# Attention by pairs of batches, with nine filler matmuls between scores and graph, in an attention, graph and LSTM kernel

**Trace summary.** How to read it: one execution, slowest core, us unless ns; L and a number is a source line. 1 busy time by engine, 2 the same in 40 slices (tenths; PEclk the granted TensorE clock), 3 DMA queues, 4 the chain that set the end, 5 groups by cost and what they waited for, 6 DMA issues and landing times.

```text
span 85.8 us, 1560 instructions; the slowest of 8 cores (83.9 to 85.8 us)
## 1 busy us (share of the span) xinstructions
PE 75.3 (88%) x570; PEld 65.0 (76%) x570; DVE 56.8 (66%) x171; ACT 52.5 (61%) x135; POOL 21.6 (25%) x43
## 2 busy tenths in 40 slices
PE   2968997959987998999999999999999969999900
PEld 1313556845977998989979989999999959999800
DVE  2009984999499699992285565676566675775670
ACT  2401238249573741566797959776977758877730
POOL 6505199800000028060005050000000398200030
PEclk9999999999999999999999999999999999999995
DMA  0969993000000000000000000000000002200001
GB/s 0 160 222 273 273 243 152 8 0 4 0 0 0 0 8 0 0 0 0 0 4 0 0 0 8 0 0 0 0 0 0 8 0 92 92 0 0 0 25 37
DMA packets 1884, 3.44 MB, mean 40 GB/s; under 512 B 339, under 2 KB 1494, under 8 KB 1750
## 3 DMA queue, kind: packets, MB, share of 16 engines
q1 hardware_dynamic: 1590, 3.03, 13.1%
q10 hardware_dynamic: 288, 0.33, 1.1%
HBM read 2.84 MB, written 0.52 MB: 39 GB/s over the span
## 4 chain that ended last, share of the span: by engine, by line
PE 48%; DVE 25%; ACT 11%; DMA 6%; POOL 5%; issue 2%
PE ps L574 12%; PE ps L641 10%; DMA X<-x_in 6%; PE ps L471 4%; POOL rstd L302 3%; ACT tanh_c L399 3%; DVE stats L731 3%; PE ps L587 3%; DVE prob L786 3%; DVE rmax L784 3%; PE ps L593 3%; PE ps L588 3%; ACT prob L375 2%; PE ps L559 2%; DVE xn L755 2%; PE ps L551 2%
## 5 line engine op out<-in xcount | busy, mean ns | idle before, releaser
L574 PE MATMUL ps<-H,W_lstm 128*128 128x128 f32 (+2 forms) x116 | 18.2, 301 | 0.8 <-DVE H L846 0.8
L574 PEld LDWEIGHTS ps<-H,W_lstm 128*128 128x128 f32 x116 | 15.9, 191 | 1.5 <-DVE H L846 1.0
L641 PE MATMUL ps<-h,W_lstm 128*128 128x128 f32 (+2 forms) x96 | 15.4, 304 | 0.0
L641 PEld LDWEIGHTS ps<-h,W_lstm 128*128 128x128 f32 x96 | 13.5, 191 | 0.3
L399 ACT ACTIVATE tanh_c<-cell 128x256 f32<-128x256 f32 (+2 forms) x22 | 7.9, 357 | 6.9 <-DVE cell L838 4.2
L302 POOL TENSOR_TENSOR rstd<-veps,minus_half 128x2 f32<-128x2 f32 x8 | 5.9, 758 | 23.2 <-DVE veps L744 23.2
L393 ACT ACTIVATE gate_i<-ps,half_bias 128x256 f32<-128x256 f32 (+2 forms) x22 | 8.9, 407 | 2.4 <-PE ps L641 1.3
L393 ACT ACTIVATE gate_o<-ps,half_bias 128x256 f32<-128x256 f32 (+2 forms) x22 | 9.3, 421 | 0.0
L393 ACT ACTIVATE gate_g<-ps,bias 128x256 f32<-128x256 f32 (+2 forms) x22 | 9.0, 409 | 0.0
L653 PE MATMUL ps<-warm_bf 128*128 128x512 bf16 x20 | 6.7, 492 | 2.2 <-DVE ones L859 1.6
L339 POOL TENSOR_SCALAR prob<-H 128x128 f32<-128x128 f32 x7 | 2.3, 324 | 25.4 <-DVE H L846 25.4
(11 more groups left out here) (97 smaller groups left out, 148.2 us busy)
## 6 DMA issues: line engine op xcount, KB each, us to landing
W_lstm<-WihT_in SPq DMA_DIRECT2D x1, 1024.0 KB, 8.0
W_lstm<-WhhT_in SPq DMA_DIRECT2D x1, 768.0 KB, 10.3
out<-prob SPq DMA_DIRECT2D x2, 192.0 KB, 1.9
X<-x_in SPq DMA_DIRECT2D x1, 256.0 KB, 6.2
wqkv<-W_qkv_in ACTq DMA_DIRECT2D x1, 192.0 KB, 6.0
X<-x_in ACTq DMA_DIRECT2D x1, 128.0 KB, 5.7
X<-x_in SPq DMA_DIRECT2D x1, 128.0 KB, 5.5
adj_both<-adj_in SPq DMA_DIRECT2D x1, 128.0 KB, 5.8
```

Of the source, the lines that this page charges most:

```text
L574: l = mm(as_tokens(gate_sums_of(it, gate), it), W_lstm[:, 0, it.p - 1, gate * P:(gate + 1) * P], tokens(it), start=True, stop=it.first)
L641: mm(gate_sums_of(it, gate), W_lstm[:, 1, it.p - 1, gate * P:(gate + 1) * P], before(h2, it), start=False, stop=True).then_inc(gate_sums, 1)
```

**Timings so far.**

| what | value |
|---|---|
| time, median of 3 runs | 87.61 us (87.38 to 87.84) |
| time of the profiled execution | 87.89 us |
| span of its slowest core (core 5) | 85.8 us |
| spans of the eight cores | 83.9 to 85.8 us |
| busy: TensorE matmul, weight load | 75.3 us (88%), 65.0 us (76%) |
| busy: VectorE, ScalarE, GpSimd | 56.8 us (66%), 52.5 us (61%), 21.6 us (25%) |
| granted TensorE clock, core 5 | 0.990 |

**Computes.**

```python
def reference(x, adj, W, Wg0, bg0, Wg1, bg1, Wih, Whh, bih, bhh):   # x 64 x 128 x 128, adj 128 x 128
    h = maximum(layernorm(x), 0)
    q, k, v = split_heads(h @ W)                                    # 4 heads of 32
    scores = einsum('bhid,bhjd->bhij', q, k) / sqrt(32) + where(adj == 0, -inf, 0)
    x = x + merge_heads(einsum('bhij,bhjd->bhid', softmax(scores), v))
    h = maximum(layernorm(x), 0)
    h = relu(einsum('ts,bsh->bth', adj, h @ Wg0 + bg0))
    h = relu(einsum('ts,bsh->bth', adj, h @ Wg1 + bg1))
    for p in range(1, 5):                                           # windows of p tokens
        last = lstm_last(Wih[p-1], Whh[p-1], bih[p-1], bhh[p-1], windows(h, p))
        h = h.at[:, last_token_of_each_window, :].set(last)
    return x + h
```

**Change tried.** The two halves of a group's attention are now pairs of batches, each with all four heads in two PSUM banks. The query is scaled by -1/sqrt(32) as it is read out and the mask is +1e30, so the row minimum takes the place of the maximum. Two of the four halves take the exponential straight from PSUM, in eight activations of 128 columns with the minimum as bias; the other two keep the subtraction on VectorE and one activation of 1,024 columns. The row sums come from GpSimd (three halves) or from the activation's accumulator (one half). In the product with v, v is the stationary operand (32 columns) and the transposed probabilities move; the four heads fill the four 32-row parts of one output, which is read out and transposed back. The second layer norm is applied by ScalarE, with scale and shift from GpSimd, and the copies of the adjacency are gone. The orders of all engines between the scores and the LSTM change: one read-out of the transposed probabilities and one of k go to VectorE, a subtraction (hT_lo of group 1) and the bias preparations to GpSimd, and one of the two weight splits of GpSimd comes after the attention. TensorE gets nine 128x512 bf16 matmuls whose results nobody reads: three, two, and four just ahead of the graph stage.

```diff
 CORES = 8
 GROUPS = 2
 LN_EPS = 1e-5
-MASKED = -1e30
+MASKED = 1e30
 BANK = 512
 HEADS = 4
 MAX_SKIP = 4
...
+        V_BANK = (PRE_V, S0[0])
+        FUSED, ON_GPSIMD = ((0, 1), (1, 0)), ((0, 0), (0, 1), (1, 0))
...
+            def scale_and_shift(g, half):
+                n = 2 * g + half + 1
+                at = pair_at(half)
+                pool.wait_ge(var_ready[1], n)
+                g_.tensor_scalar(veps[:, 1, g, at], mv[:, 1, g, at, 1], LN_EPS, 1.0, ALU.add, ALU.mult)\
+                    .then_inc(veps_ready[1], 1)
+                g_.tensor_scalar(neg_mean[:, g, at], mv[:, 1, g, at, 0], -1.0, 1.0, ALU.mult, ALU.mult)\
+                    .then_inc(neg_mean_ready, 1)
+                rsqrt(1, g, half)
+                pool.wait_ge(neg_mean_ready, n)
+                pool.wait_ge(rstd_ready[1], n)
+                g_.tensor_tensor(shift_2[:, g, at], neg_mean[:, g, at], rstd[:, 1, g, at], ALU.mult)\
+                    .then_inc(shift_2_ready, 1)
...
+            pool.wait_ge(lstm_w_loaded[0], 16)
+            split_w(0)
+            pool.wait_ge(hT_ready, 2)
+            g_.tensor_tensor(hT_lo[1][:], hT[1][:], hT_hi[1][:].bitcast(F32), ALU.subtract).then_inc(hT_lo_ready, 1)
...
+            def sum_rows(g, half):
+                n = ON_GPSIMD.index((g, half)) + 1
+                pool.wait_ge(exp_ready, 2 * (2 * g + half + 1))
+                g_.tensor_tensor(sum_64[:], prob[g][:, half, :, 0:N // 2], prob[g][:, half, :, N // 2:N], ALU.add)\
+                    .then_inc(sum_64_ready, 1)
+                pool.wait_ge(sum_64_ready, n)
+                g_.tensor_tensor(sum_32[:], sum_64[:, :, 0:N // 4], sum_64[:, :, N // 4:N // 2], ALU.add)\
+                    .then_inc(sum_32_ready, 1)
+                pool.wait_ge(sum_32_ready, n)
+                g_.tensor_tensor(sum_16[g][:, half], sum_32[:, :, 0:N // 8], sum_32[:, :, N // 8:N // 4], ALU.add)\
+                    .then_inc(sum_16_ready, 1)
+            sum_rows(0, 0)
+            sum_rows(0, 1)
+            scale_and_shift(0, 0)
+            sum_rows(1, 0)
+            scale_and_shift(0, 1)
+            scale_and_shift(1, 0)
+            scale_and_shift(1, 1)
+            split_w(1)
...
-            def exp(g, half):
-                act.wait_ge(shifted, 2 * g + half + 1)
-                a_.activation(half_of(prob[g], half), half_of(prob[g], half), ACT.Exp, scale=SCALE)\
-                    .then_inc(exp_ready, 1)
+                read(v_sb[g][:], ps[:, V_BANK[g], :], v_done, g + 1, v_ready)
+            def exp(g, half, bank):
+                act.wait_ge(rmin_ready, 2 * g + half + 1)
+                for c in range(bank * 2 * PB, (bank + 1) * 2 * PB):
+                    total = None if (g, half) in ON_GPSIMD else row_sum[g][:, half, c:c + 1]
+                    l = a_.activation(prob[g][:, half, c, :], pair_banks(g, half)[:, c, :], ACT.Exp,
+                                      bias=rmin[g][:, half, c:c + 1], scale=-1.0, accum_out=total)
+                l.then_inc(exp_ready, 1)
+            def exp_fused(g, half):
+                act.wait_ge(shifted, FUSED.index((g, half)) + 1)
+                a_.activation(prob[g][:, half], prob[g][:, half], ACT.Exp, scale=-1.0).then_inc(exp_ready, 2)
             def read_probT(g, half):
-                b = S0[g] + half * HALF
-                read(half_of(probT[g], half), ps[:, b:b + HALF, :], probT_done, 2 * g + half + 1, probT_ready)
+                read(probT[g][:, half], pair_banks(g, half), probT_done, 2 * g + half + 1, probT_ready[g][half])
+            def read_oT(g, half):
+                read(part(oT[g], half), oT_bank(g, half), oT_done, 2 * g + half + 1, oT_ready)
...
+            def normalize_2(g, half):
+                act.wait_ge(shift_2_ready, 2 * g + half + 1)
+                for b in pair(half):
+                    l = a_.activation(hn2[g][:, b, :], X[:, g * GB + b, :], ACT.Relu, bias=shift_2[:, g, b:b + 1],
+                                      scale=rstd[:, 1, g, b:b + 1])
+                l.then_inc(hn2_ready, 1)
...
             read_q(0)
             read_k(0)
             read_hT(1)
+            read_q(1)
             read_v(0)
-            exp(0, 0)
-            read_q(1)
-            read_k(1)
+            exp(0, 0, 0)
+            exp(0, 0, 1)
+            exp_fused(0, 1)
+            read_probT(0, 0)
+            exp_fused(1, 0)
+            read_oT(0, 0)
+            exp(1, 1, 0)
+            exp(1, 1, 1)
+            read_oT(0, 1)
+            read_probT(1, 0)
             read_v(1)
-            exp(0, 1)
-            read_probT(0, 0)
-            read_probT(0, 1)
-            exp(1, 0)
-            exp(1, 1)
-            read_probT(1, 0)
             read_probT(1, 1)
-            for stage in (graph_u1, graph_h1, graph_u2, graph_H):
-                for half in range(2):
-                    stage(0, half)
+            normalize_2(0, 0)
+            read_oT(1, 0)
+            read_oT(1, 1)
+            graph_u1(0, 0)
+            normalize_2(0, 1)
+            graph_h1(0, 0)
+            graph_u1(0, 1)
+            graph_u2(0, 0)
+            graph_h1(0, 1)
+            normalize_2(1, 0)
+            graph_H(0, 0)
+            graph_u2(0, 1)
             graph_u1(1, 0)
-            graph_u1(1, 1)
+            graph_H(0, 1)
             graph_h1(1, 0)
-            graph_h1(1, 1)
+            normalize_2(1, 1)
             act.wait_ge(bias_ready, 1)
             gates(items[0])
+            graph_u1(1, 1)
             tanh(items[0])
             gates(items[1])
+            graph_h1(1, 1)
             graph_H(1, 0)
             tanh(items[1])
             graph_H(1, 1)
...
+                if g:
+                    pe.wait_ge(oT_ready, 1)
                 for b in range(GB):
-                    l = mm(ps[:, PRE_V, b * D:(b + 1) * D], hT[g][:, b * N:(b + 1) * N], wqkv[:, 2 * D:3 * D],
+                    l = mm(ps[:, V_BANK[g], b * D:(b + 1) * D], hT[g][:, b * N:(b + 1) * N], wqkv[:, 2 * D:3 * D],
                            start=True, stop=True)
                 l.then_inc(v_done, 1)
...
-                       start=True, stop=False)
+            def put_mask(g, bank):
+                mm(batches(ps[:, S0[g] + bank, :]), ident_bf[:], mask[:].unsqueeze(1).to_broadcast([P, GB, N]),
+                   start=True, stop=False)
             def scores(g):
-                for b in range(GB):
-                    at = slice(b * N, (b + 1) * N)
+                for swap in range(2):
+                    if swap:
+                        pe.wait_ge(banks_turned, g + 1)
+                    for n in range(PB):
+                        for k in range(2):
+                            for half in range(2):
+                                h = 2 * k + (half ^ swap)
+                                rows = slice(h * HD, (h + 1) * HD)
+                                at = slice((half * PB + n) * N, (half * PB + n + 1) * N)
+                                l = mm(pair_banks(g, half)[:, h * PB + n, :], qT[g][rows, at], kT[g][rows, at],
+                                       start=False, stop=swap == 1 and n == PB - 1)
+                    l.then_inc(scores_done if swap else banks_turned, 1)
+            def transpose_prob(g, half):
+                for bank in range(2):
+                    pe.wait_ge(exp_ready, 4 * g + 2 * half + bank + 1)
...
+            def attend(g, half):
+                pe.wait_ge(probT_ready[g][half], 1)
+                for n, b in enumerate(pair(half)):
                     for h in range(HEADS):
-                        rows = slice(h * HD, (h + 1) * HD)
-                        l = mm(ps[:, S0[g] + h, at], qT[g][rows, at], kT[g][rows, at], start=False, stop=b == GB - 1)
-                l.then_inc(scores_done, 1)
-            def transpose_prob(g, half):
-                pe.wait_ge(exp_ready, 2 * g + half + 1)
-                for h in heads_of(half):
-                    l = transposed(ps[:, S0[g] + h, :], prob[g][:, h, :].rearrange("p (b n) -> p b n", b=GB))
-                l.then_inc(probT_done, 1)
-            def attend(g, half):
-                pe.wait_ge(probT_ready, 2 * g + half + 1)
-                for h in heads_of(half):
-                    for b in range(GB):
-                        c = (b * HEADS + h) * VC
-                        l = mm(ps[:, S0[g] + h, b * PV:(b + 1) * PV], probT[g][:, h, b * N:(b + 1) * N],
-                               v_ext[g][:, c:c + PV], start=True, stop=True)
-                l.then_inc(att_done, 1)
+                        l = mm(oT_bank(g, half)[h * HD:(h + 1) * HD, n * N:(n + 1) * N],
+                               v_sb[g][:, b * D + h * HD:b * D + (h + 1) * HD], probT[g][:, half, h * PB + n, :],
+                               start=True, stop=True)
+                l.then_inc(oT_done, 1)
+            def attend_back(g, half):
+                pe.wait_ge(oT_ready, 2 * g + half + 1)
+                for n, b in enumerate(pair(half)):
```

(117 more changed lines are left out.)

**Outcome.** Change in run time: +2.9%.

The changed kernel takes 90.20 us (median of 4 executions, 89.79 to 90.96) where the kernel before takes 87.72 us (4 executions, 87.38 to 88.00): a ratio of 1.029, 95% interval 1.020 to 1.039, so it is 2.9% slower. The forecast was 86.3 us, faster, with a range of 84.3 to 88.2 us.

A forecast was written before the change was run, and what follows sets the result against it. A chain through four engines, its time set by when the graph stage starts and whether it stays dense: first mix near 32.2 against 34.30 us, less 0.8 us of waits, leaves 1.3 us; predicted 86.3 us, range 84.3 to 88.2.

The forecast's parts named there:

- TensorE's saving: Product with v falls from 7.6 to 2.3 us, eight transposes back add about 1.0 us: net 4 us less TensorE work.
- ScalarE sets the pace up to the graph stage: Between scores and graph, ScalarE's summed work from 18.0 us puts its last read-out at 30.6 us, first mix near 32.2 us.
- The gain at the graph's start: First mix near 32.2 us against 34.30 us for the old start-up's end; 1.3 us left after added graph-stage waits.
- The graph stage: Waits about 0.8 us more, as each half's read-out and normalization lie between matmuls.
- The way to the other side: GpSimd's row sums and power queue, group 0's graph stage stalls between halves with ScalarE overloaded: 88.6 us; slower 0.19.

**Why the prediction was wrong.**

**Main cause.** The attention by pairs does save TensorE's time, but the orders of work put around it cost more than it saves. From the first scores to the first matmuls of the LSTM an undisturbed core needs 35.3 us where the kernel before needs 33.2 us. Two pieces were measured by taking them out alone: the interleaved order of the graph stage costs 1.3 us (15.06 to 13.75 us with the old order), and the four filler matmuls ahead of it 0.86 us (13.20 to 12.34 us from the last scores to the first mix, the first matmul of the graph stage). A third is ScalarE's normalization ahead of a read-out for which TensorE waits: with the two swapped, the first mix comes 0.75 us earlier and no core falls to half clock. With these three out, GpSimd's subtraction no longer behind the weights, and its row sums ahead of the scale and shift, the same stretch took 32.3 us and the kernel 86.73 us, beside 87.69 us of the kernel before (ratio 0.985, interval 0.979 to 0.992). So the arithmetic of the change was a gain, and the loss is one of placement.

**Where the forecast's 3.9 us went.** For a core whose first scores start at 13.8 us the prediction put the first mix at 32.2 us, and it came at 34.03 us, 1.8 us later; it compared that with an instruction that was 0.86 us too late; and it gave 0.8 us to the graph stage, which took 1.45 us more. Together that is 3.3 us of the 3.9 us between 86.3 and 90.2 us. The rest, by this sum, is what some cores lost at half clock or in waiting for weights.

**TensorE's saving: right in direction, 2.6 us and not 4.** The prediction gave 2.3 us for the 64 instructions of the turned product, by the rate of the scores, in place of 7.6 us. Sixteen take 0.64 us, so 2.6 us in all. The Trainium skill, page TensorEngine Tiling (Array Packing), section Key Properties, says that tiles operate independently and can load weights and multiply in parallel; the trace agrees, with 0.04 us for each of these instructions against 0.12 us before. The eight transposes back were given 1.0 us and take 1.7 us at full clock, 0.38 to 0.44 us for each pair; eight transposes in one stretch, those of the probabilities, take 1.05 us. And the prediction put the scores at no change: in their new order, alternating between banks and with a wait halfway, they take 1.54 us for each group instead of 1.17 us, 0.7 us in all.

**ScalarE sets the pace up to the graph stage: right, and mis-sized.** Its activation of 128 columns takes 0.27 us (eight in 2.16 us), as estimated; with the row sum accumulated it takes 0.35 us (eight in 2.79 us), which wasn't counted. The sum of ScalarE's durations gave the end of its last read-out as 30.6 us. In the changed kernel core 4, with first scores at 13.81 us, has that read-out here:

```profile
32.46 0.38 ACT L415 ACTIVATE oT<-ps 128x256 f32<-128x256 f32 x1 [1.13 <-PE ps L625]
```

Of the missing 2.2 us, 1.1 us are idle time of ScalarE between its last two read-outs, where a transpose and a product of TensorE stand in single file; 0.6 us are the accumulated sums; and the later start, as the first exponential began at 18.59 us and not at 18.0, covers the rest. Adding up one engine's work left out that another had to answer in the middle.

**The gain at the graph's start: a slip of 0.86 us.** The prediction put the new first mix, at 32.2 us, against 34.30 us in the kernel before. But 34.30 us was the second mix there; the first began at 33.44 us in the same core (start, duration, engine, line, operation):

```profile
33.44 0.64 PE L540 MATMUL ps<-adj_r,xn 128*128 128x128 f32 x4
```

By the prediction's own numbers the gain was 33.44 - 32.2 - 0.8 = 0.4 us, not 1.3 us. Like must be compared with like: the same instruction in both kernels.

**The graph stage: right in sign, half in size.** It was given 0.8 us of added waits and took 1.45 us more. The reason given, read-outs and normalizations between the matmuls, was only half right. With the old order and the same work on ScalarE the stage is 0.15 us longer than before the change, and with the normalization on VectorE and the new order it took 15.9 us. The order of the halves costs the time. The likely reason, argued and not isolated, is that with both halves side by side TensorE has the other half's matmuls to do while one is read out.

**The clock: not foreseen.** In the profiled execution three of the changed kernel's eight cores fell to half clock (0.50 in the windows of 33 to 35 us in core 0), 1.2 to 1.5 us after the end of a wait of 1.4 us, and lost 1.5 us each: 1.05 us before the graph stage, 0.85 us of it in fillers that took twice as long (1.71 us), and 0.45 us in it. With the read-out ahead of the normalization the wait is 0.7 us, no core falls, and the time is 88.9 us. The Trainium skill, page TensorE: Matmul & The Clock Gate, section What's actually happening, says that the array's clock is throttled by default and activity releases it; the trace agrees in that core 0 fell in the third of three windows of 1 us in which TensorE was busy for 0.00, 0.76 and 0.50 us. The five cores with the same wait that didn't fall show that the wait makes the fall possible and not certain. No run here varied alone what decides between them. Nor is half clock the whole loss of time: in two of the four executions the slowest core had a mean clock of 0.992 and 0.986, as cores without a fall have, and these took 89.79 us.

**The way to the other side: named, but not as it came.** The prediction gave 88.6 us for GpSimd's row sums and powers queueing behind each other while the stage stalls between its halves. In the measured kernel that queue costs nothing that the intervals show: moving the row sums alone left both as they were (20.3 and 15.05 us), and the time was 91.6 us, not lower. It is real all the same, hidden under the fillers and the order: once those were out, with the swap and the subtraction, it cost 1.5 us in the graph stage and the clock on six cores, 88.87 us against 86.73 us.

**GpSimd behind the weights: not foreseen.** The subtraction for group 1 stands behind a split of weights that land 9 us after their issue. Cores that get there before the weights wait 1.3 to 2.6 us (TensorE's wait for hT_lo) or a few tenths; with the read-out ahead of the normalization, two of the three cores that waited long were the slowest two, 87.8 and 88.1 us against 86.0 to 86.6 us. With the subtraction first, among other edits, all eight start-ups agree within 0.04 us. It was not moved alone.

**What stays open.** Whether the five fillers in the middle hold the clock in some cores: without them two more cores of one execution fell (four instead of two), but the counts vary from execution to execution. What ScalarE's accumulated sums, the new order of the scores and the place of the subtraction cost in time wasn't tried for any of them by itself.

**What to carry to other kernels.**

Cost a change of several engines' orders by following one chain through all of them, and compare the same instruction before and after; a sum over the busiest engine leaves out the answers it must wait for. Filler matmuls are free only where TensorE waits longer than they last: these four stood after the last wait and cost 0.86 us, while taking away 0.75 us of the wait ahead of them, by swapping two blocks of work on ScalarE, kept the clock on all cores. And where a chain is shortened, look at the queue that was hidden behind it: moving one block of work in GpSimd's queue gained nothing in the changed kernel and 2.1 us once the rest was mended.

**What the runs showed of the hardware that was not expected.**

- A fall from 2.4 to 1.2 GHz behind a wait of only 1.4 us and thin work, in three of eight cores with the same program, lasting 3.4 us in each; in one core of the kernel without the last fillers it lasted 6.8 us. Single waits of 1.7 and 2.5 us for hT_lo, earlier in the program, passed in other cores without a fall, and one of 2.6 us was followed by one.
- An accumulated row sum adds an instruction of its own to each activation (a read of the accumulator): 0.35 us instead of 0.27 us for 128 columns.
- Scores that alternate between banks, with a wait of TensorE for itself halfway, take 1.54 us where the order of the kernel before takes 1.17 us for the same 32 instructions. Which of the two makes the difference wasn't tried.
